# A three-part transformer layer: expert results of the first part stored to two rows per token and summed in the attention's norm

**Trace summary.** How to read it: one execution, slowest core, us unless ns; L and a number is a source line. 1 busy time by engine, 2 the same in 40 slices (tenths; PEclk the granted TensorE clock), 3 DMA queues, 4 the chain that set the end, 5 groups by cost and what they waited for, 6 DMA issues and landing times.

```text
span 2490.6 us, 46131 instructions; the slowest of 8 cores (2300.2 to 2490.6 us)
## 1 busy us (share of the span) xinstructions
PE 1791.3 (72%) x17132; PEld 1105.1 (44%) x17132; DVE 937.4 (38%) x2100; ACT 1168.4 (47%) x1726; POOL 698.9 (28%) x692
## 2 busy tenths in 40 slices
PE   1045788388558645998889989898235888988795
PEld 1035667266447532443222222232124666777673
DVE  4054334044123213553243434334355334443432
ACT  3042333043123213443999999998043343443432
POOL 1013444244233310443020211112011444434431
PEclk9977899789778867998999999999655899999897
DMA  9834748955973993123755747567742545638646
GB/s 200 187 136 122 121 70 152 167 93 105 207 134 52 166 212 104 52 64 67 116 98 98 150 80 147 100 131 124 304 169 102 179 65 146 195 61 306 140 115 195
DMA packets 104283, 338.23 MB, mean 136 GB/s; under 512 B 38018, under 2 KB 46594, under 8 KB 97538
## 3 DMA queue, kind: packets, MB, share of 16 engines
q0 software_dynamic: 78720, 261.02, 51.9%
q1 hardware_dynamic: 25346, 74.26, 9.1%
HBM read 963.85 MB, written 130.02 MB: 439 GB/s over the span
## 4 chain that ended last, share of the span: by engine, by line
PE 55%; DMA 18%; issue 9%; DVE 8%; another core or an unknown queue 5%; ACT 4%; POOL 1%; SPq 0%; DVEq 0%; ACTq 0%; POOLq 0%
PE pt L708 17%; DMA bb<-b,wl_u 8%; PE pm L722 7%; PE pov L1101 7%; PE psc L1082 7%; PE pz L1105 4%; DMA acc_d<-y_sb,to_u 3%; PE pe L935 2%; PE pv L913 2%; PE po L935 2%; PE pwo L1120 2%; PE piv L426 1%; DMA w1s<-w1c,wl_u 1%; PE ptrg L693 1%
## 5 line engine op out<-in xcount | busy, mean ns | idle before, releaser
L708 PE MATMUL pt<-hT,w1s 128*128 128x128 bf16 x9984 | 652.7, 228 | 241.4 <-ACT hT L787 168.7
L708 PEld LDWEIGHTS pt<-hT,w1s 128*128 128x128 bf16 x9984 | 617.1, 103 | 289.4 <-issue 274.8
L1093 ACT ACTIVATE E_sb<-psc,bias 128x1024 bf16<-128x1024 f32 x512 | 533.7, 1134 | 34.5 <-PE psc L1082 29.2
L803 ACT ACTIVATE v<-v 128x512 f32<-128x512 f32 x156 | 98.1, 629 | 495.8 <-DVE v L746 471.7
L746 DVE TENSOR_SCALAR v<-pt,bb 128x128 f32<-128x128 f32 x624 | 175.2, 343 | 393.0 <-DMA bb<-b,wl_u 264.9
L722 PE MATMUL pm<-w2s,acT 128*128 128x512 bf16 x1248 | 288.0, 384 | 21.5 <-DVE y_sb L774 20.7
L1101 PE MATMUL pov<-E_sb,v_sb 128*64 128x512 bf16 x1024 | 209.0, 404 | 33.2 <-DVE of L1149 32.9
L796 ACT ACTIVATE ln<-pt,bb 128x128 f32<-128x128 f32 x624 | 176.1, 364 | 108.4 <-remote 102.9
L752 DVE TENSOR_SCALAR ln<-ln 128x512 f32<-128x512 f32 x156 | 69.4, 445 | 407.2 <-ACT ln L796 393.9
L1082 PE MATMUL psc<-q_sb,k_sb 64*128 64x512 bf16 x1024 | 201.3, 385 | 21.1 <-ACT E_sb L1093 2.5
L409 PE MATMUL ptrn<-idb_sb,hb 128*128 128x128 bf16 x256 | 32.4, 307 | 253.9 <-DVE hb L390 253.2
(11 more groups left out here) (172 smaller groups left out, 2236.4 us busy)
## 6 DMA issues: line engine op xcount, KB each, us to landing
w1b<-w1c POOLq DMA_DIRECT2D x64, 512.0 KB, 7.9
xt<-acc_d SPq DMA_DIRECT2D x32, 512.0 KB, 4.8
w2b<-w2c POOLq DMA_DIRECT2D x32, 512.0 KB, 9.6
xb<-x SPq DMA_DIRECT2D x4, 2048.0 KB, 10.9
w1s<-w1c POOLq DMA_DIRECT2D x4, 2048.0 KB
h_d<-hb SPq DMA_DIRECT2D x8, 1024.0 KB, 5.1
acc_d<-xb SPq DMA_DIRECT2D x4, 2048.0 KB, 11.3
x_d<-xt SPq DMA_DIRECT2D x16, 512.0 KB, 10.0
```

Source lines behind the costliest of these rows:

```text
L708: mm = T.matmul(p_t1[b][:, i * TG:(i + 1) * TG], w1s[s][:, a:a + 128], hT[N % 2][:, dc * TG:(dc + 1) * TG], start=(dc == 0), stop=(dc == N ...
L803: A.activation(v0[h], v0[h], AF.Silu, scale=ALPHA).then_inc(sl_ok, 1)
L1093: A.activation(E_sb[s % 4], p_sc[s % 2], AF.Exp, bias=bias[:, s // 16:s // 16 + 1], scale=0.125).then_inc(ex_ok, 1)
```

**Starting point.**

| | before |
|---|---|
| median of 3 runs | 2476.45 us (2475.84 to 2482.28) |
| profiled execution, its own time | 2491.72 us |
| its span | 2490.6 us |
| spans of the 8 cores | 2300.2 to 2490.6 us |
| PE busy | 1791.3 us (72%) |
| ACT busy | 1168.4 us (47%) |
| DVE busy | 937.4 us (38%) |
| software DMA queue (GpSimd's) | 78720 packets, 261.02 MB, 51.9% of 16 engines |
| hardware DMA queue (SyncE's) | 25346 packets, 74.26 MB, 9.1% |

**Task.**

```python
x = x + 0.5 * moe(layernorm(x))
x = x + attention(layernorm(x))        # 16 heads of 64, rotary, bias wo_b
x = x + 0.5 * moe(layernorm(x))

def moe(x):                            # 8 experts, each token uses 2
    h = x * rsqrt(mean(x * x) + eps) * norm_w
    vals, idx = top_k(h @ gate_w.T + gate_b, 2)
    wts = softmax(vals)
    t1 = h @ mlp1_w[e].T + mlp1_b[e]   # 1024 -> 2048
    glu, lin = min(t1[::2], 7), clip(t1[1::2], -7, 7)
    y = (glu * sigmoid(1.702 * glu) * (lin + 1)) @ mlp2_w[e].T + mlp2_b[e]
    return x + sum of the two y, weighted with wts
```

**Modification.**

- The first part's groups store their weighted rows plainly, each (token, choice) to a row of its own in y_d (token, or token + 2048); nothing waits for the store before. Rows that pad a group point out of bounds. The second part still accumulates in out, and there the store trails its group by 3 turns, not 2.
- The first norm stage no longer writes x to the array of results. Its scale and shift are kept for all tokens (s1, nb1), and the next block of x is loaded once the first activation has read the old one, after no store. hb has three buffers for two.
- The attention's norm reads x and both rows of y for each tile of 128 tokens; DVE sums them in two passes, and the sum is stored to x1_d for the residual. The statistics are taken per tile, not per 4 tiles.
- In each turn the biases are issued ahead of w2; the wait for the results of the group before now stands ahead of both.

```diff
-    acc_d = internal("acc_d", [S + 128, D], F32)
+
+    y_d = internal("y_d", [2 * S, D], F32)
+    x1_d = internal("x1_d", [S, D], F32)
     x2_d = internal("x2_d", [S, D], F32)
     w1b, w2b = internal("w1b", [1024, 16384]), internal("w2b", [1024, 8192])
-
-    acc = [acc_d, out]
...
             Y.wait_ge(h_ok, inv * NTC + 4 * b + 4)
-            Y.dma_start(rows(h_d, b), hb[b % 2].rearrange("p (t d) -> p t d", t=4)).then_inc(h_st[b % 2], 16)
-            Y.wait_ge(xp_ok, inv * NTC + 4 * b + 4)
-            Y.dma_start(rows(acc[inv], b), xb[b % 2].rearrange("p (t d) -> p t d", t=4)).then_inc(xr_st[b % 2], 16)
+            Y.dma_start(rows(h_d, b), hb[:, b % 3 * 4 * D:(b % 3 + 1) * 4 * D].rearrange("p (t d) -> p t d", t=4)
+                        ).then_inc(h_st[b % 3], 16)
+            if inv == 0:
+                Y.wait_ge(up_ok, 4 * b + 4)
+            else:
+                Y.wait_ge(xp_ok, 4 * b + 4)
+                Y.dma_start(rows(out, b), xb[b % 2].rearrange("p (t d) -> p t d", t=4)).then_inc(xr_st[b % 2], 16)
             if b + 2 < 4:
-                Y.wait_ge(xr_st[b % 2], 16 * (2 * inv + b // 2 + 1))
+                if inv == 1:
+                    Y.wait_ge(xr_st[b % 2], 16 * (b // 2 + 1))
                 load(b + 2)
+
+
+    def h_there(inv, b):
+        return 16 * (2 * inv + 1 + b // 3 if b % 3 == 0 else inv + 1)
...
-            A.wait_ge(up_ok, m + 1)
-            A.activation(xb[i][:, t * D:(t + 1) * D], xb[i][:, t * D:(t + 1) * D], AF.Identity,
-                         bias=nb1[i][:, t:t + 1], scale=s1[i][:, t:t + 1]).then_inc(xp_ok, 1)
+            if inv == 1:
+                A.wait_ge(up_ok, m + 1)
+                A.activation(xb[i][:, t * D:(t + 1) * D], xb[i][:, t * D:(t + 1) * D], AF.Identity,
+                             bias=nb1[:, tc:tc + 1], scale=s1[:, tc:tc + 1]).then_inc(xp_ok, 1)
...
-        own.mark(V.tensor_scalar(tm, tk, 0.5, dummy, ALU.is_lt, ALU.mult))
-        V.tensor_scalar(from_u, tk, -1.0, 0.0, ALU.add, ALU.max)
-        own.settle()
-        V.scalar_tensor_tensor(to_u, tk, -1.0, tm, ALU.add, ALU.add).then_inc(ix_ok, 1)
+
+        own.mark(V.tensor_scalar(tm, tk, 0.5, dummy[:, inv:inv + 1], ALU.is_lt, ALU.mult))
+        own.mark(V.tensor_scalar(tz, tk, -1.0, 0.0, ALU.add, ALU.max))
+        own.settle()
+        own.mark(V.tensor_copy(ti, tz))
+        own.settle()
+        own.mark(V.tensor_scalar(from_u, ti, S - 1, None, ALU.bitwise_and))
+        own.settle()
+        V.tensor_tensor(to_u, (tz, from_u)[inv], tm, ALU.add).then_inc(ix_ok, 1)
...
+    def y_there(N):
+        return 16 * (N // 4 + 1)
+
+
+
     def pool_add(inv, n):
         N, g = inv * NG + n, ORDER[n]
-        if N >= 1:
-            G.wait_ge(y_st, 16 * N)
         G.wait_ge(yg_ok, N + 1)
-        G.indirect_dma_start(acc[inv], bass.IndirectOffsetOnAxis(to_u[:, g:g + 1], 0), y_sb[N % 4], None,
-                             bounds_check=last_a, oob_is_err=True, compute_op=ALU.add).then_inc(y_st, 16)
+        if inv == 0:
+            G.indirect_dma_start(y_d, bass.IndirectOffsetOnAxis(to_u[:, g:g + 1], 0), y_sb[N % 4], None,
+                                 bounds_check=last_y, oob_is_err=False).then_inc(y_st[N % 4], 16)
+        else:
+            G.wait_ge(y_st[(N - 1) % 4], y_there(N - 1))
+            G.indirect_dma_start(out, bass.IndirectOffsetOnAxis(to_u[:, g:g + 1], 0), y_sb[N % 4], None,
+                                 bounds_check=last_o, oob_is_err=True, compute_op=ALU.add).then_inc(y_st[N % 4], 16)
...
-        for i in range(2):
-            G.wait_ge(h_st[i], 32 * (inv + 1))
+        for b in range(1, 4):
+            G.wait_ge(h_st[b % 3], h_there(inv, b))
         for n in range(4):
             pool_rows(inv, n)
         G.wait_ge(tab_ok, inv + 1)
-        G.wait_ge(zt_st, 32)
-        for i in range(2):
-            G.wait_ge(xr_st[i], 32 * (inv + 1))
+        if inv == 1:
+            G.wait_ge(zt_st, 16)
+            for i in range(2):
+                G.wait_ge(xr_st[i], 32)
         for n in range(2):
             pool_bb(n)
         pool_w1(inv, 2)
         pool_bb(2)
         pool_w2(inv, 2)
+        lag = 2 + inv
         for n in range(NG):
             N = inv * NG + n
             if n + 4 < NG:
                 G.wait_ge(tg_ok, N + 1)
                 pool_rows(inv, n + 4)
-            if n >= 2:
-                pool_add(inv, n - 2)
+            if n >= lag:
+                pool_add(inv, n - lag)
             if NEXT[n]:
                 G.wait_ge(t1_ok, 4 * (N + 1))
                 pool_w1(inv, NEXT[n])
             if n >= 1 and NEXT[n - 1]:
                 G.wait_ge(m2_ok, 2 * N)
-                pool_w2(inv, NEXT[n - 1])
                 G.wait_ge(ye_ok, 2 * N)
                 pool_bb(NEXT[n - 1])
+                pool_w2(inv, NEXT[n - 1])
             if inv == 0 and 8 <= n < 16:
                 pool_table(n - 8)
             if inv == 0 and 0 <= n - LAST2 - 1 < 5:
                 G.wait_ge(m2_ok, 2 * (LAST2 + 1))
                 pool_proj_weights(n - LAST2 - 1)
-        pool_add(inv, NG - 2)
-        pool_add(inv, NG - 1)
+        for n in range(NG - lag, NG):
+            pool_add(inv, n)
...
+    def parts(tc):
+        t = tc % 4
+        if tc >= 4 or tc == 0:
+            return xt[tc % 2], xt[2], xt[3]
+        return (xt[1], xe[0], xe[1])[t - 1], ye[2 * t - 2], ye[2 * t - 1]
+
...
+    def fetch_x(tc):
+        Y.dma_start(parts(tc)[0], xin[tc * 128:(tc + 1) * 128, :]).then_inc(xt_ld[x_place(tc)], 16)
+
+    def fetch_y(tc):
+        for k in range(2):
+            Y.dma_start(parts(tc)[1 + k], y_d[k * S + tc * 128:k * S + (tc + 1) * 128, :]).then_inc(yt_ld[y_place(tc)], 16)
+
+    def store_x1(tc):
+        Y.wait_ge(xs_ok, tc + 1)
+        Y.dma_start(x1_d[tc * 128:(tc + 1) * 128, :], parts(tc)[0]).then_inc(xs_st[tc % 4], 16)
+
+
+    def refetch_x(tc, was):
+        Y.wait_ge(u_ok, was + 1)
+        Y.wait_ge(xs_st[was % 4], 16 * (was // 4 + 1))
+        fetch_x(tc)
+
+    def fetch_table(st, jc):
+        f = slice(st * 512, st * 512 + 512)
+        Y.dma_start(cosb[jc], cos_b[jc * 128:(jc + 1) * 128, f]).then_inc(cs_ld[jc], 16)
+        Y.dma_start(sinb[jc], sin_b[jc * 128:(jc + 1) * 128, f]).then_inc(cs_ld[jc], 16)
+
     def sp_proj():
-        Y.wait_ge(y_st, 16 * NG)
+        Y.wait_ge(m2_ok, 2 * NG)
+        fetch_x(0)
+        fetch_x(1)
+        for i in range(4):
+            Y.wait_ge(y_st[i], 16 * len(range(i, NG, 4)))
+        fetch_y(0)
+        for tc in range(1, 4):
+            if tc >= 2:
+                fetch_x(tc)
+            fetch_y(tc)
+        Y.wait_ge(tb_st, 16 * 8)
+        for jc in range(4):
+            fetch_table(0, jc)
         for tc in range(4):
-            Y.dma_start(xt[tc], acc_d[tc * 128:(tc + 1) * 128, :]).then_inc(xt_ld[tc], 16)
-        Y.wait_ge(tb_st, 16 * 8)
+            store_x1(tc)
+        refetch_x(4, 0)
+        refetch_x(5, 1)
         for st in range(4):
...
+            a = 4 * st + 4
+            if st < 3:
+                fetch_y(a)
+                store_x1(a)
+                fetch_y(a + 1)
+                store_x1(a + 1)
+                fetch_y(a + 2)
+                refetch_x(a + 2, a)
+                refetch_x(a + 3, a + 1)
+                store_x1(a + 2)
+                fetch_y(a + 3)
+                store_x1(a + 3)
+                for jc in range(4):
+                    Y.wait_ge(tm_ok, 2 * (8 * st + 4 + jc) + 2)
+                    fetch_table(st + 1, jc)
+            if st < 2:
+                refetch_x(a + 4, a + 2)
+                refetch_x(a + 5, a + 3)
...
+    def dve_sum(tc):
+        t = tc % 4
+        xs, y0, y1 = parts(tc)
+        V.wait_ge(xt_ld[x_place(tc)], 16 * (x_turn(tc) + 1))
+        V.wait_ge(yt_ld[y_place(tc)], 32 * (y_turn(tc) + 1))
+        own.mark(V.scalar_tensor_tensor(xs, xs, s1[:, tc:tc + 1], y0, ALU.mult, ALU.add))
+        own.settle()
+        V.scalar_tensor_tensor(xs, xs, nb1[:, tc:tc + 1], y1, ALU.add, ALU.add).then_inc(xs_ok, 1)
+        V.wait_ge(xs_ok, tc + 1)
+        V.bn_stats(raw[:, t * 12:t * 12 + 6], xs[:, 0:512])
+        own.mark(V.bn_stats(raw[:, t * 12 + 6:t * 12 + 12], xs[:, 512:1024]))
+        own.settle()
+        if tc >= 4:
+            V.wait_ge(ab_ok, tc - 3)
+        own.mark(V.bn_aggr(agg[:, 2 * t:2 * t + 2], raw[:, t * 12:t * 12 + 12]))
+        own.settle()
+        V.tensor_scalar(va[:, t:t + 1], agg[:, 2 * t + 1:2 * t + 2], EPS_LN, None, ALU.add).then_inc(av_ok, 1)
...
+        dve_sum(0)
+        dve_sum(1)
         dve_shift(0)
+        dve_sum(2)
+        dve_shift(1)
+        dve_sum(3)
+        dve_shift(2)
+        dve_shift(3)
         for st in range(4):
+            a = 4 * st + 4
             if st < 3:
-                dve_stats(st + 1)
+                dve_sum(a)
+                dve_sum(a + 1)
             for p in range(8):
                 dve_rope(8 * st + p)
-                if st < 3 and p == 0:
-                    dve_shift(st + 1)
+                if st < 3:
```

(94 more changed lines are left out.)

53 lines of the change are left out of this document (20 added, 33 removed).

**Effect.** Change in run time: +1.8%.

The changed kernel took 2539.15 us, the median of 4 runs (2508.79 to 2612.32), against 2479.36 us before (4 runs, 2475.84 to 2489.81). The ratio is 1.0175, with a 95% interval of 1.0109 to 1.024: slower, clear of the noise, though whether by more or less than 2% is open. Ratios leave out the executions in which one die's cores are over 1% longer at a lower clock, and those more than 1.5% above the fastest of their kernel; medians do not.

A forecast was written before the change was run, and what follows sets the result against it. The first part was held bound by nearly full DMA in weight bursts, biases behind w2 in GpSimd's order, and the norm's store-then-load chain. Terms -15 - 36 - 15 - 10 - 6 + 8 = -74 gave 2402; 6 kept back: 2408 us, range 2362 to 2450.

The forecast's parts named there:

- +8 us for those projections: Attention's norm: three arrays read for one and two DVE passes added per tile, mostly hidden; +8 us for the first tiles.
- The prediction's own worst case: Bursts end as before, bias waits behind w1, serial x and y loads delay rotary products: 2490 us; chance of slower 0.03.
- Norm stage: First norm's chain: the store of x goes and the load can start after the first activation; about -15 us.
- Biases ahead of w2: First part: results drain while w2 moves, 12 us in each of three bursts, -36; second part's single bias waits, -15.
- No wait for an accumulation: First part: GpSimd no longer waits for accumulations, but DMA was full in those waits; only about -10 us.
- The two terms together: First part: biases ahead of w2, -36 us, and GpSimd no longer waiting for accumulations, about -10 us.
- The end: Last two accumulations, 6.13 and 6.38 us one after the other, overlap as stores: -6 us.

**Why the prediction was wrong.**

The forecast was 2408 us, 71 under the time before; the measured time is 60 over the time before. On core 7, where no pair effect is mixed in, the change cost 11 us and not a gain of some 70: the norm stage and the first groups gave 55 us and the attention's projections took 55.5. One term of the forecast, +8 us for those projections, was seven times too small, the gains from issuing biases earlier were mis-sized, and one effect, of which the rest of the 60 us is made, was not in it.

- **The main cause.** The projections of attention took 283 us instead of 228 on core 7 and 276 to 292 on all cores, and this gives back everything that the first part gains: on core 7 the norm stage gives 20.3 us and the first groups 34.4, and the projections take 55.5. The new norm needs x and two rows of y for each tile of 128 tokens. From tile 4 on there is one pair of y buffers, so the second tile of a pair waits for a load that starts only when the sum before is done; and the first tile of a stage waits because SyncE issues its loads behind tables that wait for rotary products. On core 7 DVE waited 19.9 us before second tiles of a pair and 22.9 before first tiles of a stage. In the trace DVE works in order, and the rotary products that TensorE waits for stand behind each wait and each sum. On another chip, with the loads of y left out for tiles 4 to 15, the stretch took 255 to 259 us; with both sums left out too, 229 to 233; the kernel before has 225 to 231.
- **The step that failed** was to take the new norm's work as mostly hidden, since TensorE was busy 156.83 of 160 us there and DVE only 83.05, and to price it at 8 us for the first tiles. What was taken as hidden cost 24 to 35 us for the loads and 22 to 29 for the sums of tiles 4 to 15; with both left out, 1 to 8 us remained, so the 8 us for the rest was fair. A half-idle engine hides more work only if the work comes in its gaps. Here each sum stood ahead of rotary products, and no more than two pairs of TensorE's products can wait for DVE. The prediction's own worst case, serial loads that leave DVE late by some 10 us in each of three stages, named the loads and sized them well; the sums' own time it had at nothing.
- **Norm stage**, expected -15: -20.3 and -21.5 us. Right: no store stands before the next load of x.
- **Biases ahead of w2**, expected -36 in the first part and -15 in the second: mis-sized. Alone in the first part the order, with its moved wait, shortened the first groups by 0 to 17 us on six cores and the kernel to 0.9956 (0.9915 to 0.9997) of its time; alone in the second the ratio was 0.9977 (0.9939 to 1.0014). Two things were missing. The wait for the results of the group before, which now stands ahead of w2 too, had no price: moved alone in the second part, with the old order kept, it cost some 14 us (1.0057, 1.0024 to 1.009), so that by the difference the order itself is worth some 20 there, and little is left. And the bias still stands behind the next slot's w1, the larger load: DVE's waits for biases in the first groups only fell from 208.4 to 171.8 us, and a bias load issued at 607.3 us started at 616.0, once 4.2 MB of w1 had started. On DMA order, the Trainium skill ("DMA: Bandwidth & Descriptors", section "Two DMAs through the same engine are not ordered") says that within one queue of one DMA engine descriptors start in order; the trace agrees, since the bias packets, issued after those of w1, started after them.
- **No wait for an accumulation**, expected -10 because the DMA was full anyway: too small. It was not quite full. Two late bursts moved 186 and 165 GB/s before and 201 and 198 after, at a DMA share of 0.94 and 0.90 before and 1.01 and 1.02 after. On cores 4 to 7 of another chip the first groups of the whole change were 33 to 38 us shorter, and the order alone gave 0 to 17 of it. The remainder, 19 to 37 us core by core, goes to plain stores that nobody waits for; that is a difference of two runs, and the stores alone were not tried.
- **Luck in the first part.** The two terms together, -46 us, are not far from the 34.4 us that core 7 gained there, but only because an order priced too high and stores priced too low offset each other.
- **The end**, expected -6 from overlapping stores between the first groups and attention: not seen as such, and on most cores the very end, from the last matmul on, grew by 3 to 7 us (10.8 to 17.8 on core 7). With the accumulating store 2 turns behind its group again, not 3, it took 9 to 13 us, so this goes to the third trailing accumulation.
- **Not in the forecast: a lengthened pair.** The measured changes of the stages come to +11 us on core 7. On core 5, the slowest core of the traced execution, they come to +97: 25 from the other stages and 71 from the second part's groups. In these groups the matmuls were busy 35 us longer at the slower clock (0.98 to 0.91), and TensorE's idle gaps that nothing in the profile explains grew by 42 (57.0 to 99.3 us), while other waits shrank a little. In each of the three executions that the ratio counts, one pair (4 and 5, or 6 and 7) was 41 us or more longer than the same cores in the traced kernel before. The Trainium skill ("TensorE: Matmul & The Clock Gate", section "Part 1: The HAM clock gate") says that activity sets the clock and that the same kernel can fare differently from run to run, as the gate's window is free-running; the trace agrees on the first point (gaps of 99.3 us for 57.0, a mean clock of 0.91 for 0.98), and that the phase decides which pair suffers is not shown by any run here.
- **Whether the change brings it** is not settled. On another chip the kernel before had one pair alone in 9 of 23 executions and the changed kernel beside it in 6 of 15, so there it does not. With biases issued first in the second part alone one pair was lengthened in 1 of 12 executions, with the wait moved alone in 2 of 12, in the first part alone in 2 of 12; in both parts together, as the changed kernel has it, in 3 of 4, too few to tell, and that run was not repeated. On the first chip, the kernel before stayed within 14 us in its 4 executions and the changed one did not, and no other run was made there. What recurs on the other chip is 15 us where no pair was lengthened, or 0.6%, and 21 us by the medians of all executions; the ratio, 1.0032 (0.9989 to 1.0075), leaves most of the lengthened ones out. The 1.0175 of the first chip includes them.

**What to carry to other kernels.**

Before work is moved behind a half-idle engine, look at what stands after it in that engine's order and how many buffers deep the consumer is: a wait for a load in the middle of such an order holds up everything behind it. A single buffer pair makes every second load such a wait, and a load queued behind others that wait for compute is late even when its buffer is free; to issue the loads of y ahead of the tables was not tried here. In this kernel, making the accumulating stores plain and unchained was worth more than their own landing time, since the queue stayed fuller, but the parts had to be summed elsewhere, and that cost as much. When an order is changed, price the waits that move with it. Compare stages core by core before believing a total: on core 5 +25 us of trade and +71 us of a lengthened pair stood in one number.

**What the runs showed of the hardware.**

TensorE had idle gaps for "issue" in each group on the four cores of one die, and hardly any on the other four, with the same program: on cores 4 to 7 of the first chip (30.4 to 45.3 us between 1945 and 2280 us in the kernel before; 0.2 or less on cores 0 to 3), and on cores 0 to 3 of the two others. They fall where GpSimd issues the gather and the accumulating store. In some executions they grow on two neighbouring cores at once (cores 4 and 5; cores 2 and 3; cores 0 and 1): in the second groups, from 31 to 65 us over 39 groups, that is 0.8 to 1.7 us a group, to 72 to 100 us, or 1.8 to 2.6. A group then takes about 15 to 16 us for 13 to 14, and the pair ends 40 us or more late. In one run the first groups had it instead (about 100 and 112 us of gaps on cores 2 and 3, against 36 and 53). What in the chip makes the gaps, and what makes them grow, no run here shows.

Packets of indirect loads that GpSimd issued one after the other started in the order of issue: a bias load issued at 607.3 us, some 8 us behind w1, started its packets at 616.0 to 620.1 us, after 4.2 MB of w1.
